# Tiles of zeros on TensorE ahead of the loop and in the drain of an audio tower

## The chip, the cores and the metric

The kernel runs on one core of a Trainium2 chip. The metric is the device time of the program in microseconds. The kernel before takes 2850.75 us, the median of three runs (2846.97 to 2855.18).

## The reference

The input is 64 signals of 20000 samples. Seven convolutions with 128 channels follow each other (kernel 10 stride 5, four times kernel 3 stride 2, twice kernel 2 stride 2), each with a layernorm over the channels and a gelu; 62 tokens per signal are left. Behind them stand a layernorm, a projection to 192 channels, an attention without softmax and a mixture of experts. Cut to what matters:

```python
h = x[:, None, :]
for w, g, b, s in zip(conv_ws, ln_gs, ln_bs, strides):
    h = gelu(layernorm_over_channels(conv1d(h, w, s), g, b))
h = layernorm(h) @ proj_w + proj_b                     # [64, 62, 192]
q, k, v = heads(layernorm(h) @ w_qkv + b_qkv)          # 12 heads of 16
h = h + (((q @ k.T) / 4.0) @ v) @ w_proj + b_proj
n = layernorm(h)                                       # two routers of 4 experts
common = expert(route_c, n)                            # gelu(n @ W1 + b1) @ W2 + b2
unique = expert(route_u, n)                            # only for tokens dropped by capacity
h = h + common + dropped * unique
```

## The kernel before

The signals are worked on in 32 pairs. TensorE, ScalarE, VectorE, GpSimd and SyncE each run a program of their own, written out by hand, and wait for each other on semaphores; every engine executes its program strictly in the order written.

**Ahead of the loop** TensorE waits for all weights (`load_w`), multiplies the centring matrix with the layer-0 weights, waits for VectorE (`w0_done`), makes two 128x128 products, and waits again. Then `samples(0, ...)` works out the layernorm of layer 0 for the first pair from a Gram matrix in three steps: "z" (product with the Gram matrix), "var" (variances) and "pbc" (broadcast of the inverse deviations), each with work on VectorE between. Eight calls of `l0_tile` compute layer 0 of the first pair; all eight write the same two PSUM banks, so tile k + 1 waits until ScalarE has taken tile k through its gelu (line 531). VectorE begins with a wait for `inited` and the weights.

**In the loop** `body(i)` runs the 16 convolution tiles of pair i (`conv`, line 1125), whose partial results are squared on ScalarE, summed over channels on TensorE (`colsum`, line 1139), turned into inverse deviations on VectorE by a Newton chain of eleven small operations, broadcast on TensorE (`bcast`, line 1152), multiplied on VectorE (line 696) and put through the gelu on ScalarE (line 541). Layer 0 of the next pair and the attention of pair i - 6 are woven in.

**The attention of one pair** is a chain of nine steps, `attention(p, k)`, k = 0 to 8, all in one PSUM bank: each is one to four products on TensorE and then a step on VectorE or ScalarE, and TensorE's step k + 1 waits for that. Lines 1165 (projection), 1168 (transposes, steps 1 and 7), 1171 and 1172 (q), 1175 and 1176 (k and v), 1179 and 1180 (k times v), 1185 and 1186 (times q), 1189 and 1190 (projection), 1192 and 1193 (router) are its matmuls. After steps 0 and 6 a layernorm runs on VectorE with one power on GpSimd.

**The drain** behind the loop finishes the pairs that are still under way. `drain_order()` gives one list that all engines follow: the small last layers of the pairs ("tap0", "rest", "square"), column sums ("sum", "old_sum"), broadcasts ("bcast", "old_bcast"), gelus, and the attention of the last six pairs, of which two run interleaved, in the banks `ps_a` and `ps_l0[:, 0, :]`. In rounds 1 to 4 a round is: step 0 of the newer pair, its small convolutions, step 4 of the older, the old sum, steps 5 (older), 1 (newer), 6 (older), the old broadcast, 2 (newer), 7 (older), 3 (newer), 8 (older). Behind the drain stands the routing, which needs the logits of all pairs, and then the experts' products (lines 1285, 1286 and 1295).

A matmul of float32 operands in the program is two MATMUL instructions in the trace, each with a weight load (PEld) of its own.

Of the kernel before, what the change touches and what calls it, by code (L numbers as in the profile page):

```python
# [15 lines left out]
P = 128  # L16
# [93 lines left out]
def audio_tower(nc, xt, w0, wc, aff, projw, projb, wqkv, bq, bkv, wproj, bproj, wr, br, w1, b1, w2, b2,  # L110
                ident, center, ones, onesq, gmask, rmask, vmask, amask, valid, bmask, tri, iota, ids, select, select0, partm,
                xs_dram, yc_dram, yu_dram, out):
    with ExitStack() as ctx:
        def sb(name, shape, dt=F32):
            return ctx.enter_context(nc.sbuf_tensor(name, shape, dt))

        def psum(name, shape):
            return ctx.enter_context(nc.psum_tensor(name, shape, F32))

        def sem(name):  # L120
            return ctx.enter_context(nc.semaphore(name))
# [3 lines left out]
        ps_l0 = psum("ps_l0", [P, 2, 512])  # L125
        ps_y = psum("ps_y", [P, 2, 512])
# [96 lines left out]
        h2_flat = h2[:].rearrange("p j n -> p (j n)")  # L223
        lg_flat = lg[:].rearrange("p j n -> p (j n)")

        load_w = sem("load_w")
        load_x = sem("load_x")
        inited = sem("inited")
# [113 lines left out]
        def drain_order():  # L342

            last = PAIRS - DEPTH
            out = []
            for d in range(OLD):
                p = last + d
                out.append(("att", (p, 0)))
                if d == 0:
                    out += [("tap0", (d, 10)), ("sum", 3), ("rest", (d, 10)), ("square", (d, 10))]  # L350
                    out += [("tap0", (d, 11)), ("rest", (d, 11)), ("square", (d, 11)), ("bcast", (3, 0)), ("bcast", (3, 1)),
                            ("gelu", (3, 0)), ("gelu", (3, 1)), ("att", (p, 1)), ("att", (p, 2)),
                            ("tap0", (d, 8)), ("rest", (d, 8)), ("square", (d, 8)), ("tap0", (d, 9)), ("rest", (d, 9)),
                            ("square", (d, 9)), ("old_sum", d), ("att", (p, 3)), ("old_bcast", (d, 0)), ("old_gelu", (d, 0)),
                            ("old_bcast", (d, 1)), ("old_gelu", (d, 1))]
                    continue
                for s in drains[d].slots:
                    out += [("tap0", (d, s)), ("rest", (d, s)), ("square", (d, s))]
                out += [("att", (p - 1, 4)), ("old_sum", d), ("att", (p - 1, 5)), ("att", (p, 1)), ("att", (p - 1, 6)),
                        ("old_bcast", (d, 1)), ("old_gelu", (d, 1)), ("att", (p, 2)), ("att", (p - 1, 7)), ("att", (p, 3)),  # L360
                        ("att", (p - 1, 8))]
            p = PAIRS - 1
            out += [("att", (p, 0)), ("att", (p - 1, 4)), ("att", (p - 1, 5)), ("att", (p, 1)), ("att", (p - 1, 6)), ("att", (p, 2)),
                    ("att", (p - 1, 7)), ("att", (p, 3)), ("att", (p - 1, 8))]
            return out + [("att", (p, k)) for k in range(4, ATT)]
# [246 lines left out]
        def _(dve):  # L612
# [6 lines left out]
                dve.wait_ge(dve_seq, base + links[0])  # L619


            dve.wait_ge(inited, 1)
            dve.wait_ge(load_w, 16 * N_WLOADS)
            for q in range(2):
# [417 lines left out]
        @block.tensor  # L1042
        def _(pe):
            mm = nc.tensor.matmul
            pe.wait_ge(load_w, 16 * N_WLOADS)

            last = mm(ps_a[:, 0:TAPS0], center_sb, w0_sb[:], start=True, stop=True)
            last.then_inc(w0_ps, 1)
            pe.wait_ge(w0_done, 1)
            mm(ps_a[:, 0:P], w0c, w0c, start=True, stop=True)  # L1050
            mm(ps_a[:, P:2 * P], w0c, id_sb[:], start=True, stop=True).then_inc(w0_ps, 1)
# [4 lines left out]
            def samples(i, what, G=None):  # L1056
                if what == "z":
                    pe.wait_ge(load_x, (i + 1) * (16 * XLOADS))
                    if not isinstance(i, int) or i:
                        pe.wait_ge(l0_gelu, i * 8)  # L1060
                    for h in range(2):
                        last = mm(ps_l0[:, h, 0:N], gram[:], xin[:, h, :], start=True, stop=True)
                    last.then_inc(z_ready, 1)
                elif what == "var":
                    pe.wait_ge(prod_done, i + 1)
                    if G is not None and (not isinstance(G, int) or G):
                        pe.wait_ge(newton, G * STEPS - (STEPS - 1))
                    for h in range(2):
                        for c in range(2):
                            last = mm(ps_v[64 * c:64 * c + 64, P:P + Q], vmask_sb[:, h, :], xnorm[:, h, c * Q:(c + 1) * Q],  # L1070
                                      start=(h == 0), stop=(h == 1))
                    last.then_inc(var_ready, 1)
                elif what == "pbc":
                    pe.wait_ge(newton0, i * STEPS + STEPS)
                    for h in range(2):
                        for c in range(2):
                            last = mm(ps_l0[:, h, c * Q:(c + 1) * Q], select0_sb[:, 2 * h + c, :],
                                      parts0.bitcast(BF16)[:, 1::2], start=True, stop=True)
                    last.then_inc(pbc_ready, 1)

            def l0_tile(i, k):
                h, u, g = L0_TILES[k]
                if k == 0:
                    pe.wait_ge(xn_ready, i + 1)
                else:
                    pe.wait_ge(l0_gelu, i * 8 + k)
                for a in range(2):
                    p0 = QUAD * (2 * g + a)
                    last = mm(ps_l0[:, a, 0:N], w0r[p0:p0 + 2 * TAPS0, u, :], xnorm[p0:p0 + 2 * TAPS0, h, :], start=True, stop=True)  # L1089
                last.then_inc(l0_ready, 1)  # L1090
# [105 lines left out]
            def body(i, with_old=True, with_next=True, with_att=True):  # L1196
                sums0 = False
                for what, k in order(with_old, with_next, with_att):
                    if what in ("tap0", "rest"):
                        if what == "tap0":  # L1200
                            need(i, k)
                        conv(i * NS + k, k % 2, k, int(what == "rest"))
                    elif what == "sum":
                        G = (i - 1 if k == 3 else i) * NG + k
                        colsum(G, 4 * G + 4, g=k, samples_too=i + 1 if k == 1 and with_next else None)
                    elif what == "bcast":
                        g, pair = k
                        G = (i - 1 if g == 3 else i) * NG + g
                        bcast(G, 2 * G + pair, g, pair)
                    elif what == "att":  # L1210
                        attention(i - DEPTH, k)
                    elif what == "l0":
                        l0_tile(i + 1, k)
                    elif what == "var":
                        samples(i + 1, what, i * NG)
                    elif what in ("z", "pbc"):
                        samples(i + 1, what)

            for what in ("z", "var", "pbc"):
                samples(0, what)  # L1220
            for k in range(8):
                l0_tile(0, k)
            body(0, with_old=False, with_att=False)
# [3 lines left out]
                body(j + DEPTH)  # L1227
            body(PAIRS - 1, with_next=False)
            for what, k in drain_order():
                if what == "att":  # L1230
                    attention(*k)
                elif what in ("tap0", "rest"):
                    d, s = k
                    if what == "tap0":
                        pe.wait_ge(gelu_done, drains[d].need[s])
                    S = drains[d].S + drains[d].slots.index(s)
                    conv(S, S % 2, s, int(what == "rest"), drains[d].mini)
                elif what == "sum":
                    G = NG * PAIRS - NG + k
                    colsum(G, 4 * G + 4, g=k)  # L1240
                elif what == "bcast":
                    g, pair = k
                    G = NG * PAIRS - NG + g
                    bcast(G, 2 * G + pair, g, pair)
                elif what == "old_sum":
                    colsum(drains[k].G, drains[k].S + len(drains[k].slots), sorted(s - 8 for s in drains[k].slots), 2)
                elif what == "old_bcast":
                    d, pair = k
                    bcast(drains[d].G, drains[d].before + drains[d].pairs.index(pair), 2, pair, [s - 8 for s in drains[d].slots])
# [165 lines left out]
```

## Time and profile before

| what | us |
|---|---|
| median of three runs | 2850.75 |
| the profiled execution's own time | 2848.68 |
| its span, first to last instruction | 2846.8 |
| TensorE busy in the span | 2589.0 (91%) |
| ScalarE busy | 1312.8 (46%) |
| VectorE busy | 1290.6 (45%) |
| stage ahead of the loop, first matmul to first convolution | 21.1 to 70.1 |
| drain, end of the loop's last matmul to the last router product | 2215.5 to 2363.0 |

Busy time is the time in which an engine's instructions run; the matmuls' ends are modelled, and a matmul's time includes its way through the array, so that matmuls that follow each other overlap. In the second part of the page the span is cut into 40 slices of about 71 us with one digit each, the busy share in tenths; the row PEclk is TensorE's granted clock in tenths of full speed. The clock has two levels, 2.4 GHz (1.0) and 1.2 GHz (0.5); a value between is a mean over a stretch.

### The profile page before, as it was taken

How to read it: one execution, taken by the hardware profiler on the slowest of the kernel's cores; microseconds unless marked ns; L12 is line 12 of the kernel's file. 1: busy time of each engine (PE TensorE's matmuls, PEld its weight loads, DVE VectorE, ACT ScalarE, POOL GpSimd, SP SyncE). 2: the span in 40 equal slices, each digit the busy share in tenths (PEclk: the TensorE clock that was granted, in tenths of full speed). 3: DMA queues.
4: the chain of work that ended last, by engine and by line, in shares of the span. 5: the costliest groups of instructions: out<-in, count | busy, mean ns of one | idle time of the engine just before them, and what ended most of it. 6: DMA issues, size and time to landing. Idle time of an engine off the chain costs nothing.

```text
span 2846.8 us, 46469 instructions
## 1 busy us (share of the span) xinstructions
PE 2589.0 (91%) x14824; PEld 1368.4 (48%) x14825; DVE 1290.6 (45%) x3529; ACT 1312.8 (46%) x2015; POOL 175.4 (6%) x206
## 2 busy tenths in 40 slices
PE   3999999999999999999999999999999782899960
PEld 1444444444444444444444444444444351889960
DVE  2344444444444444444444444444444344553341
ACT  1555555555555555555555555555555310223320
POOL 2000000000000000000000000000000003022322
PEclk7999999999999999999999999999999765899985
DMA  5000000000000000000000000000000005112212
GB/s 153 5 5 5 7 7 5 5 5 5 5 5 5 5 5 5 5 5 5 5 5 5 5 5 5 5 6 6 5 0 1 1 0 168 41 60 70 74 47 67
DMA packets 59572, 58.25 MB, mean 20 GB/s; under 512 B 12136, under 2 KB 55240, under 8 KB 59408
## 3 DMA queue, kind: packets, MB, share of 16 engines
q1 hardware_dynamic: 53392, 45.19, 5.8%
q0 software_dynamic: 6144, 12.59, 1.6%
q8 instruction: 21, 0.34, 0.1%
q14 instruction: 15, 0.12, 0.0%
HBM read 36.21 MB, written 21.53 MB: 20 GB/s over the span
## 4 chain that ended last, share of the span: by engine, by line
issue 83%; PE 11%; POOL 2%; DVE 1%; SPq 1%; DMA 1%; POOLq 0%; DVEq 0%; ACT 0%
PE ps_r L1295 4%; PE ps_y L1285 2%; PE ps_l L1285 2%; PE ps_y L1286 2%; PE ps_l L1286 1%; POOL pool L502 1%; SPq L416 0%; DMA pool<-in_w 0%; PE ps_a L1259 0%; PE ps_v L1275 0%; SPq L417 0%; POOL pool L467 0%; PE ps_v L1276 0%; DMA pool<-yu_dram,src 0%; POOL trs L478 0%
## 5 line engine op out<-in xcount | busy, mean ns | idle before, releaser
L1125 PE MATMUL ps_y<-pool 128*128 128x500 f32 (+2 forms) x3262 | 1434.9, 573 | 0.0
L1125 PEld LDWEIGHTS ps_y<-pool 128*128 128x128 f32 x3262 | 567.0, 191 | 576.9 <-issue 497.5
L537 ACT ACTIVATE pool<-ps_y 128x500 f32<-128x500 f32 (+1 forms) x521 | 305.9, 587 | 998.0 <-PE ps_y L1125 998.0
L696 DVE TENSOR_TENSOR pool<-pool,ps_r 128x1000 f32<-128x1000 f32 x262 | 312.9, 1194 | 451.3 <-PE ps_r L1152 450.2
L541 ACT ACTIVATE pool<-pool,aff_sb 128x1000 f32<-128x1000 f32 (+2 forms) x330 | 333.0, 1031 | 24.0 <-DVE pool L696 24.0
L531 ACT ACTIVATE pool<-ps_l,aff_sb 128x1000 f32<-128x1000 f32 x256 | 303.3, 1185 | 25.9 <-PE ps_l L1089 25.9
L538 ACT ACTIVATE pool<-ps_y 128x500 f32<-128x500 f32 (+1 forms) x521 | 302.9, 581 | 0.0
L1089 PE MATMUL ps_l<-pool 20*128 20x500 f32 x1024 | 284.5, 632 | 13.9 <-ACT pool L531 12.6
L657 DVE TENSOR_SCALAR pool<-ps_v 128x125 f32<-128x125 f32 (+1 forms) x165 | 48.8, 311 | 353.2 <-PE ps_v L1139 352.0
L478 POOL TENSOR_TENSOR trs<-tv,mhalf 128x1 f32<-128x1 f32 x64 | 35.4, 553 | 2309.1 <-DVE tv L711 2309.1
L1152 PEld LDWEIGHTS ps_r<-pool,select_sb 32*128 32x128 bf16 x2084 | 60.5, 92 | 217.9 <-issue 184.9
L1139 PEld LDWEIGHTS ps_v<-pool,onesq_sb 128*32 128x32 f32 x4168 | 107.7, 110 | 88.4 <-issue 84.0
L1139 PE MATMUL ps_v<-pool,onesq_sb 128*32 128x125 f32 (+1 forms) x4168 | 143.0, 273 | 1.0 <-ACT pool L537 0.7
L1295 PE MATMUL ps_r<-pool 128*128 x744 | 131.4, 327 | 0.0
L1152 PE MATMUL ps_r<-pool,select_sb 32*128 32x125 bf16 (+1 forms) x2084 | 106.5, 218 | 24.0 <-DVE pool L677 20.8
L1089 PEld LDWEIGHTS ps_l<-pool 20*128 20x128 f32 x1024 | 78.8, 188 | 97.8 <-ACT pool L531 47.3
L1295 PEld LDWEIGHTS ps_r<-pool 128*128 128x128 f32 x744 | 119.5, 190 | 1.4 <-issue 1.3
L604 ACT ACTIVATE pool<-ps_l 128x512 f32<-128x512 f32 (+1 forms) x62 | 30.4, 491 | 149.6 <-PE ps_l L1286 147.4
L604 ACT ACTIVATE pool<-ps_y 128x512 f32<-128x512 f32 (+1 forms) x62 | 30.4, 491 | 132.6 <-PE ps_y L1286 132.6
L1285 PE MATMUL ps_y<-pool 128*128 128x128 f32 x372 | 75.0, 284 | 6.6 <-DVE pool L974 6.6
L1286 PE MATMUL ps_y<-pool 65*128 65x128 f32 x372 | 74.3, 282 | 0.0
L1285 PE MATMUL ps_l<-pool 128*128 128x128 f32 x372 | 73.8, 280 | 0.6 <-DVE pool L974 0.6
(245 smaller groups left out, 2352.8 us busy)
## 6 DMA issues: line engine op xcount, KB each, us to landing
pool<-in_xt SPq DMA_DIRECT2D x480, 19.5 KB
xs_dram<-zrow SPq DMA_DIRECT2D x31, 192.0 KB, 2.8
pool<-xs_dram SPq DMA_DIRECT2D x62, 96.0 KB, 1.9
pool<-in_w SPq DMA_DIRECT2D x8, 576.0 KB
yc_dram<-pool SPq DMA_DIRECT2D x34, 96.0 KB
pool<-in_w SPq DMA_DIRECT2D x8, 384.0 KB
out_dram<-h SPq DMA_DIRECT2D x8, 372.0 KB
yu_dram<-pool SPq DMA_DIRECT2D x28, 96.0 KB
```

What stands on the lines that cost most here:

```text
L531: nc.scalar.activation(act0[:, r:r + 3:2, :, 0:Q], ps_l0[:, :, 0:N].rearrange("p a (b q) -> p a b q", b=2), ACT.Gelu, bias=aff_sb[:, 1, 0: ...
L537: nc.scalar.activation(sq[:, s % 4, 0:n], ps_y[:, bank, 0:n], ACT.Square).then_inc(sq_done, 1)
L538: nc.scalar.activation(ycp[:, 4 * half + s % 4, 0:n], ps_y[:, bank, 0:n], ACT.Identity).then_inc(ycopy_done, 1)
L541: return nc.scalar.activation(dst, src, ACT.Identity if layer == 7 else ACT.Gelu, bias=aff_sb[:, 1, layer:layer + 1], scale=aff_sb[:, 0, l ...
L696: tt(y, y, ps_r[:, :, 0:N], ALU.mult).then_inc(norm_done, 1)
L1089: last = mm(ps_l0[:, a, 0:N], w0r[p0:p0 + 2 * TAPS0, u, :], xnorm[p0:p0 + 2 * TAPS0, h, :], start=True, stop=True)
L1125: last = mm(ps_y[:, bank, at_s:at_s + n].rearrange("p (b q) -> p b q", b=2), wcv[:, TAP0[layer] + k, :], row, start=(k == 0), stop=(k == l ...
L1139: last = mm(ps_v[QUAD * j:QUAD * (j + 1), 0:w], onesq_sb[:, q, :], sq[:, j, q * w:(q + 1) * w], start=(q == 0), stop=(q == 3))
L1152: last = mm(ps_r[:, a, q * w:(q + 1) * w], select_sb[QUAD * j:QUAD * (j + 1), q, :], parts[QUAD * j:QUAD * (j + 1), 0:w].bitcast(BF16)[:, ...
L1285: mm(at_f, w1_cur[k][:, 0, f * P:(f + 1) * P], xt_ch[k][:, 0, :], start=True, stop=False)
L1286: last = mm(at_f, w1_cur[k][0:CB + 1, 1, f * P:(f + 1) * P], xt_ch[k][0:CB + 1, 1, :], start=False, stop=True)
L1295: last = mm(out_banks[k][:, 0:C2], hid[k][:, f, :], w2_all[:, bass.ds(e * (FC * C2) + f * C2, C2)], start=(f == 0), stop=(f == FC - 1))
```

## The change

A tile `idle_sb` of 128x128 float32 zeros is made by VectorE at the start of its program. TensorE gets a helper, `busy(n, bank)`, which multiplies that tile with itself n times into 128 columns of a PSUM bank that nothing reads at that time. It is called

- 10 times with n = 4 in a loop ahead of the wait for the weights,
- with 16 after the first product, in front of the wait for `w0_done`,
- with 4, 20 and 4 behind "z", "var" and "pbc" of the first pair,
- with 5 in the drain ahead of every attention step, column sum and old broadcast: 54 + 6 + 6 calls.

The last matmul of a call signals nothing; the next instruction of the program follows it in TensorE's order.

```diff
+        idle_sb = sb("idle_sb", [P, P])
+        idle_ready = sem("idle_ready")
...
+            nc.vector.memset(idle_sb[:], 0.0).then_inc(idle_ready, 1)
             dve.wait_ge(inited, 1)
...
+            def busy(n, bank):
+
+                for _ in range(n):
+                    mm(bank[:, 0:P], idle_sb[:], idle_sb[:], start=True, stop=True)
+
+            pe.wait_ge(idle_ready, 1)
+            with pe.Fori(0, 10):
+                busy(4, ps_y[:, 1, :])
             pe.wait_ge(load_w, 16 * N_WLOADS)
...
             last.then_inc(w0_ps, 1)
+            busy(16, ps_y[:, 1, :])
             pe.wait_ge(w0_done, 1)
...
-            for what in ("z", "var", "pbc"):
+            for what, n in (("z", 4), ("var", 20), ("pbc", 4)):
                 samples(0, what)
+                busy(n, ps_y[:, 1, :])
...
             for what, k in drain_order():
+                if what in ("att", "sum", "old_sum", "old_bcast"):
+                    busy(5, ps_l0[:, 1, :])
                 if what == "att":
```

TensorE's program from its start to the layer-0 tiles of the first pair, before (the names are the tiles written and read; `pool` is one large buffer that holds most of them; a row is one or several instructions of the program):

```order
L1047 MATMUL ps_a<-w_sb,pool 128x10
L1050 MATMUL ps_a<-pool 128x128
L1051 MATMUL ps_a<-id_sb,pool 128x128
L1062 MATMUL ps_l<-pool,gram 128x500 x2
L1070 MATMUL ps_v<-pool,vmask_sb 64x250 x4
L1077 MATMUL ps_l<-pool,select_sb 128x250 x4
L1089 MATMUL ps_l<-pool 128x500 x16
```

The same place in the changed program:

```order
L1052 MATMUL ps_y<-idle_sb 128x128 x4
L1055 REGISTER_ALU
L1055 COMPARE_AND_BRANCH
L1059 MATMUL ps_a<-w_sb,pool 128x10
L1052 MATMUL ps_y<-idle_sb 128x128 x16
L1063 MATMUL ps_a<-pool 128x128
L1064 MATMUL ps_a<-id_sb,pool 128x128
L1075 MATMUL ps_l<-pool,gram 128x500 x2
L1052 MATMUL ps_y<-idle_sb 128x128 x4
L1083 MATMUL ps_v<-pool,vmask_sb 64x250 x4
L1052 MATMUL ps_y<-idle_sb 128x128 x20
L1090 MATMUL ps_l<-pool,select_sb 128x250 x4
```

The order of the other rows is as it was; the zero tiles stand between them, and none among the layer-0 tiles. In the drain, TensorE's rows of the last round from step 1 of the newer pair to step 7 of the older, before:

```order
L1168 MATMUL ps_l<-id_sb,pool 128x128 x2
L1189 MATMUL ps_a<-pool 128x192
L1190 MATMUL ps_a<-pool 128x192
L1171 MATMUL ps_l<-pool 128x128
L1172 MATMUL ps_l<-pool 128x128
L1171 MATMUL ps_l<-pool 64x128
L1172 MATMUL ps_l<-pool 64x128
L1168 MATMUL ps_a<-id_sb,pool 128x128 x2
```

And now:

```order
L1181 MATMUL ps_l<-id_sb,pool 128x128 x2
L1052 MATMUL ps_l<-idle_sb 128x128 x5
L1202 MATMUL ps_a<-pool 128x192
L1203 MATMUL ps_a<-pool 128x192
L1052 MATMUL ps_l<-idle_sb 128x128 x5
L1184 MATMUL ps_l<-pool 128x128
L1185 MATMUL ps_l<-pool 128x128
L1184 MATMUL ps_l<-pool 64x128
L1185 MATMUL ps_l<-pool 64x128
L1052 MATMUL ps_l<-idle_sb 128x128 x5
L1181 MATMUL ps_a<-id_sb,pool 128x128 x2
```

Nothing changes places; five zero tiles stand ahead of every step. The lines of the changed kernel are higher by up to 16.

## Rows read from the trace of the kernel before

**Rows 1.** The page, its second part: busy tenths and granted clock in 40 slices.

```profile
PE   3999999999999999999999999999999782899960
PEclk7999999999999999999999999999999765899985
```

**Rows 2.** Windows: stretch, length, busy (instructions) per engine, granted clock, DMA share, GB/s.

```profile
43.50:70.10 26.60, 16.23 (x33) 4.03 (x33) 0.00 (x0) 9.58 (x8) 0.00 (x0) 0.50 0.13 33
...
2215.50:2363.00 147.50, 114.30 (x471) 68.61 (x470) 60.47 (x200) 33.43 (x78) 6.63 (x12) 0.65 0.00 1
```

**Rows 3.** Timeline, FFN products: start, length, engine, line, operation, count, [idle before].

```profile
2501.20 0.39 PE L1285 MATMUL ps_y<-pool 128*128 128x128 f32 x2
...
2503.66 0.39 PE L1286 MATMUL ps_y<-pool 65*128 65x128 f32 x2
...
2515.30 0.64 PE L1286 MATMUL ps_y<-pool 65*128 65x128 f32 x2
...
2517.86 0.64 PE L1286 MATMUL ps_y<-pool 65*128 65x128 f32 x2
```

**Rows 4.** Timeline of TensorE ahead of the loop.

```profile
27.59 0.80 PE L1050 MATMUL ps_a<-pool 128*128 128x128 f32 x2 [5.89 <-DVE credit L638]
...
30.04 3.69 PE L1062 MATMUL ps_l<-pool,gram 128*128 128x500 f32 x4 [1.23 <-DVE pool L643]
...
41.21 1.01 PE L1077 MATMUL ps_l<-pool,select_sb 128*128 128x250 bf16 x4 [5.06 <-DVE pool L677]
...
43.52 2.04 PE L1089 MATMUL ps_l<-pool 20*128 20x500 f32 x4 [1.29 <-DVE pool L704]
...
70.09 7.50 PE L1125 MATMUL ps_y<-pool 128*128 128x500 f32 x12
```

**Rows 5.** Timeline, the same kinds of step at full clock, in the loop.

```profile
77.42 1.84 PE L1062 MATMUL ps_l<-pool,gram 128*128 128x500 f32 x4
...
79.10 6.04 PE L1125 MATMUL ps_y<-pool 128*128 128x500 f32 x14
...
103.42 1.11 PE L1089 MATMUL ps_l<-pool 20*128 20x500 f32 x4
```

**Rows 6.** Timeline, attention steps of the drain at full clock.

```profile
2243.04 0.91 PE L1175 MATMUL ps_a<-pool 128*128 128x384 f32 x2
...
2243.89 0.91 PE L1176 MATMUL ps_a<-pool 64*128 64x384 f32 x2
...
2260.42 0.30 PEld L1179 LDWEIGHTS ps_a<-pool 128*128 128x128 f32 x2
...
2264.59 0.59 PE L1189 MATMUL ps_a<-pool 128*128 128x192 f32 x2 [0.15 <-ACT pool L522]
...
2265.12 0.59 PE L1190 MATMUL ps_a<-pool 64*128 64x192 f32 x2
...
2325.30 0.49 PE L1171 MATMUL ps_a<-pool 128*128 128x128 f32 x2
...
2326.49 0.43 PE L1172 MATMUL ps_a<-pool 64*64 64x128 f32 x2
```

**Rows 7.** Waits of TensorE in the drain: total us, times, longest us.

```profile
PE ps_l L1165 <- ACT nout L541: 3.5, 1, 3.5
PE ps_l L1168 <- DVE pool L713: 3.4, 3, 2.6
PE ps_r L1152 <- DVE pool L696: 3.2, 2, 1.8
...
PE ps_a L1165 <- ACT nout L541: 2.7, 1, 2.7
```

**Rows 8.** Timeline of the drain, an attention step at half clock.

```profile
2267.05 0.80 PE L1171 MATMUL ps_l<-pool 128*128 128x128 f32 x2
```

## The prediction

> **What bounds the kernel now.** I began with the page: TensorE is busy at 9 tenths or more in nearly every slice between the first and the FFN, at a granted clock of 9 tenths of full speed or more; only the first slices and four slices from about 2200 us on show less [rows 1]. So the loop in the middle is bound by TensorE's own stream, and the change leaves that loop alone. What it touches are two stretches, which I then took apart by the windows view and the timeline.
>
> Ahead of the loop the eight layer-0 tiles run from 43.5 to 70.1 us, with TensorE busy 16.23 of 26.60 us at clock 0.50 [rows 2]. The drain behind the loop runs from 2215.5 to 2363.0 us, 147.5 us, with TensorE busy 114.30 us at a mean clock of 0.65 [rows 2]. There are two levels, 0.5 and 1.0, so 0.65 is full speed for 30% of the drain and half speed for 70%. The drain therefore has two kinds of loss: 33 us in which TensorE waits, and 80 us of work at half speed. After the drain the routing and the FFN follow in series, so a microsecond won or lost in either stretch moves the end by as much.
>
> **The change ahead of the loop.** TensorE gets 40 zero tiles before the weights are there, then 16, 4, 20 and 4 behind four steps; VectorE gets one memset, which runs while it would wait for the weights. The price of a tile: one 128x128x128 float32 product is two passes. In the FFN, where tiles of one shape follow each other, the twelve products of one expert tile start from 2501.20 to 2503.66 us at full clock, eleven steps of 0.224 us; at half clock, from 2515.30 to 2517.86 us, six steps of 0.427 us [rows 3].
>
> - 40 tiles: 9.0 us at full clock, 17.1 at half. TensorE's first matmul, which waits for the weights, ends at 27.59 - 5.89 = 21.7 us [rows 4], so they are covered by the wait for the weights either way. If the loop's branch cost over 1 us an iteration the cover would go; nothing in the trace shows such a branch alone.
> - 16 tiles: 3.6 or 6.8 us, in a wait of 5.89 us. 20 tiles: 4.5 or 8.5 us, in one of 5.06. The last 4: 0.9 or 1.7 us, in one of 1.29 [rows 4]; the first 4 stand before the wait for VectorE's product of the same shape, so in about as much. At full clock all of it is hidden; at half clock throughout, it sticks out by 0.9 + 0.4 + 3.4 + 0.4 = 5.1 us. That is the upper end of this part.
>
> What they can give back, if the clock is full by 27.6 us: the gram products 3.69 to 1.84 us; the first layer-0 tile 2.04 to 1.11 [rows 4, 5]; the pair of 128x128 products ahead of them and the broadcast, 1.01 us at half clock, by some 0.4 each (an estimate: the same ratio on all but the end of the last matmul). Together 1.85 + 0.93 + 0.8 = 3.6 us. The other seven layer-0 tiles would give 7 x 0.93 = 6.5 us more and the first 12 convolution passes 7.50 - 12 x 0.43 = 2.3 us (14 passes took 6.04 at full clock) [rows 4, 5], but only if the clock stays up through a stage in which TensorE has no zero tiles. I count these at nothing: in this stage TensorE is busy 61% of the time and the clock stayed at half for all 26.6 us [rows 2]; at full clock it would be busy 1.11 of about 2.4 us, which is less. And in the drain the clock fell within some 6 us of attention steps, as the next part shows. So I take -3.6 us, with ends at -12.4 and +5.1.
>
> **The change in the drain.** 54 attention steps, 6 column sums and 6 old broadcasts each get 5 tiles: 66 groups, 330 tiles. I work out the drain as TensorE's stream at full clock plus the waits that stay.
>
> - Zero tiles: 330 x 0.224 = 73.8 us. The other end: where shapes change, products stand farther apart, 0.40 us on average in the attention step of four products [rows 6]; were zero tiles like that, 132 us. A group repeats one shape, so the FFN row is nearest.
> - Real work at full clock. Steps 4, a sum, 5, 1 and 6 ran from 2260.42 to 2265.71 us at full clock, 4.9 us without their two short waits and the end of the last matmul; step 2 takes 1.55 us, step 3 takes 1.7 [rows 6]. Steps 0, 7 and 8 and one broadcast are an estimate, 1.8 us together, from step 6, whose pair of 192 columns takes 0.53 [rows 6]. That is 9.95 us a round, six rounds 59.7; a second sum and three more broadcasts in the first round 1.7. The convolutions: 24 passes of 500 columns at 0.42 us are 10.1, and the small layers' 12 passes of 248 and 26 of 124 columns by proportion 5.2. Sum 76.7 us.
> - How a group starts and what it does to the step behind it: behind a step of another shape the first weights cannot load early (up to 0.19 us, 12.5 us in all), but the following step, which mostly begins with the zero tile's shape, loses the same start of its own. I take nothing, with -6 and +12.5 as ends.
> - Waits that stay. In a round, TensorE's waits for the Newton chain, the layernorm and ScalarE have two or three groups of 1.1 us between cause and use, and vanish. Five are not covered in full [rows 7]: 2.7 for the first output less one group, 1.5; of the 3.2 for VectorE's product, 1.4 with no group before it and 0.6 of the other; 3.5 less one group, 2.3; and the last layernorm's 2.6 less one group, 1.4. Sum 7.2 us.
>
> Drain after: 73.8 + 76.7 + 7.2 = 157.7 us against 147.5, **10.2 us longer**. Seen the other way: the clock gives back 114.3 - 76.7 = 37.6 us, the zero tiles fill 33.2 - 7.2 = 26 us of waits, and they cost 73.8. What is late next is TensorE itself: it is in order, so a group that is longer than the wait behind it delays that step, and in the middle rounds nearly every one is. The waits have room for 26 us of tiles, and 74 are put in.
>
> This needs the clock to stay full. The zero groups are half of the stream and repeat the dense FFN pattern, at which the page shows 9 tenths [rows 1], so I take full. The trace warns: from 2260.4 us the attention steps started at full clock with waits under 1 us, and at 2267.05 the two passes that take 0.49 us at full clock take 0.80 [rows 6, 8]. TensorE that is merely not idle does not hold the clock.
>
> The Trainium skill (TensorE: Matmul & The Clock Gate, section Why this matters for your kernels) has it that avoiding long idle gaps between matmul bursts keeps the clock up. These rows differ: the clock fell with no such gap. By the page's rule the layer-0 stage, whose waits are 1.3 us, would keep the clock, and the first part would come out at rival one's -12.4 us.
>
> **Sum.** The profiled execution took 2848.7 us (span 2846.8 and 1.9 around it). 2848.7 - 3.6 + 10.2 = 2855.3. It lies 2.1 us under the median of the three runs; on that median, 2850.75 + 6.6 = 2857 us.
>
> **Rivals.**
> 1. Faster: the clock, once up, holds through the layer-0 tiles and the first convolutions, -12.4 us, and the groups' starts come out at their good end, drain 151.7 us, +4.2. Net -8.2: 2843 us; with all but 3 us of the waits filled as well, 2839, which I give it. For it: only idle gaps of 1.3 us there. Against: rows 8, and the same stage at half clock never rose.
> 2. Slower: the low-use attention steps between the groups pull the clock down for part of the drain. Work at half clock takes about 1.9 times as long (0.427 against 0.224 us a tile), so each tenth of the 150 us of stream that runs at half adds some 14 us: at one tenth 2871, at two tenths 2885. It decides from the first 2 us on, since the forecast stands that near the bound. For it: rows 8. Against: half of the stream is dense.
> 3. The change doesn't do what it says: zeros do not lift the clock. Then tiles cost 330 x 0.427 = 141 us, the real work 1.9 x 76.7 = 146, waits near 4: drain 291 us, +143.5, and +5.1 ahead: about 2999. Against: every long dense stretch in the trace is at full clock, and nothing shows that values matter.
>
> **How the numbers follow.** A measurement of this kernel tells 0.3%, 8.6 us, from no change: faster is under 2842.2, slower over 2859.3. Forecast 0.48 (own range 2849 to 2866: 0.02 faster, 0.33 same, 0.13 slower), rival one 0.22 (0.19 faster, 0.03 same), rival two 0.25 (0.01, 0.02, 0.22), rival three 0.05 (slower). So faster 0.22, same 0.38, slower 0.40. The range 2841 to 2880 leaves out the far end of rival one, the upper half of rival two and rival three.
>
> **What would show it.** In the changed profile: the gram product near 1.84 us and the later layer-0 tiles at 2.04 (1.1 would be rival one); zero tiles 0.22 us apart; the drain's granted clock over 0.95 and its length near 158 us, with TensorE idle under 10 us in it. A drain clock of 0.9 or less is rival two. Zero tiles closer than 0.2 us, or a drain under 145 us, would make the forecast wrong.

## The result and the profile after

The changed kernel takes 2860.11 us (median of seven runs, 2856.46 to 2862.29) against 2848.71 for the kernel before beside it on the same chip: 1.0035 times as long, 95% interval 1.0023 to 1.0047, or 11.4 us more. Forecast were 6.6 us more, 2857 us, in a range of 2841 to 2880.

The profiled executions, stage by stage (the weights' arrival lies in the first row):

| stage | before, us | after, us | difference |
|---|---|---|---|
| start to first convolution | 70.1 | 65.7 | -4.4 |
| first convolution to the loop's last matmul | 2145.4 | 2144.7 | -0.7 |
| drain | 147.5 | 161.0 | +13.5 |
| behind the drain | 483.8 | 486.9 | +3.1 |
| span | 2846.8 | 2858.3 | +11.5 |

The page's two TensorE rows, beside [rows 1]: the clock's 7 6 in the two slices that make up most of the drain has become 9 9, and TensorE's 7 8 there 9 9, yet the drain is longer. The 6 8 that is left stands where 5 8 stood, in the drain's last 13 us and the routing behind it.

```profile
PE   6999999999999999999999999999999992899960
PEclk7999999999999999999999999999999996899985
```

Windows of the changed kernel, columns as in [rows 2]: the layer-0 tiles, the drain, and four stretches of the drain.

```profile
43.00:66.00 23.00, 14.09 (x29) 3.62 (x30) 0.00 (x0) 8.45 (x8) 0.00 (x0) 0.54 0.16 44
2210.44:2371.40 160.96, 154.15 (x1130) 125.94 (x1130) 61.67 (x201) 34.38 (x78) 6.63 (x12) 0.98 0.00 1
...
2220.00:2230.00 10.00, 8.32 (x53) 6.37 (x52) 2.74 (x3) 4.51 (x7) 0.00 (x0) 0.83 0.00 0
2230.00:2240.00 10.00, 10.00 (x84) 6.53 (x82) 4.03 (x14) 2.13 (x4) 0.00 (x0) 1.00 0.01 2
2240.00:2250.00 10.00, 7.64 (x37) 4.77 (x38) 4.23 (x11) 3.28 (x5) 0.56 (x1) 0.83 0.00 0
...
2260.00:2371.40 111.40, 110.05 (x810) 93.27 (x808) 42.06 (x144) 18.23 (x48) 5.52 (x10) 1.00 0.00 1
```

TensorE is busy 154 of 161 us where it was busy 114 of 147.5, at 0.98 of full speed in place of 0.65. The layer-0 stage has kept its half clock. In the drain the clock dipped twice, in the two stretches at 0.83, a mean of its two levels.

TensorE's timeline ahead of the loop, beside [rows 4]:

```profile
1.13 12.02 PE L1052 MATMUL ps_y<-idle_sb 128*128 128x128 f32 x80 [1.13 <-DVE idle_sb L624]
20.68 0.60 PE L1059 MATMUL ps_a<-w_sb,pool 128*128 128x10 f32 x2 [7.54 <-DMA br_sb<-in_br]
21.13 5.26 PE L1052 MATMUL ps_y<-idle_sb 128*128 128x128 f32 x32
27.18 0.49 PE L1063 MATMUL ps_a<-pool 128*128 128x128 f32 x2 [0.79 <-DVE credit L641]
...
29.12 1.94 PE L1075 MATMUL ps_l<-pool,gram 128*128 128x500 f32 x4 [1.23 <-DVE pool L646]
...
40.46 1.11 PE L1102 MATMUL ps_l<-pool 20*128 20x500 f32 x4 [0.40 <-DVE pool L707]
44.20 1.64 PE L1102 MATMUL ps_l<-pool 20*128 20x500 f32 x4 [2.63 <-ACT pool L533]
47.11 2.04 PE L1102 MATMUL ps_l<-pool 20*128 20x500 f32 x4 [1.28 <-ACT pool L533]
...
65.70 6.69 PE L1138 MATMUL ps_y<-pool 128*128 128x500 f32 x12
```

The 40 tiles are done by 13.15 us and 7.54 us of the wait for the weights remain; the gram product takes 1.94 us where it took 3.69, the first layer-0 tile 1.11 where it took 2.04. Then ScalarE's first gelu keeps TensorE waiting for 2.63 us, the clock falls, and from the third tile on all is as before. The kernel before has the same wait at its second tile:

```profile
48.19 2.04 PE L1089 MATMUL ps_l<-pool 20*128 20x500 f32 x4 [2.63 <-ACT pool L531]
```

A piece of the drain's last round in the changed kernel, and TensorE's waits in the whole drain (total us, times, longest us):

```profile
2349.08 1.28 PE L1052 MATMUL ps_l<-idle_sb 128*128 128x128 f32 x10
2350.20 0.49 PE L1202 MATMUL ps_a<-pool 128*128 128x192 f32 x2
2350.62 0.59 PE L1203 MATMUL ps_a<-pool 64*128 64x192 f32 x2
2351.14 1.38 PE L1052 MATMUL ps_l<-idle_sb 128*128 128x128 f32 x10
2352.36 0.39 PE L1184 MATMUL ps_l<-pool 128*128 128x128 f32 x2
2352.67 0.49 PE L1185 MATMUL ps_l<-pool 64*128 64x128 f32 x2
...
2353.81 1.38 PE L1052 MATMUL ps_l<-idle_sb 128*128 128x128 f32 x10
```

```profile
PE ps_l L1178 <- ACT nout L543: 2.2, 1, 2.2
PE ps_r L1165 <- DVE pool L699: 1.6, 2, 1.4
PE ps_a L1178 <- ACT nout L543: 1.4, 1, 1.4
PE ps_l L1181 <- DVE pool L716: 1.3, 1, 1.3
PE ps_r L1165 <- DVE pool L680: 0.3, 1, 0.3
```

A group of five holds TensorE for 1.12 us behind a transpose, which has the zero tile's shape (2349.08 to 2350.20), and for 1.22 us behind other steps (2351.14 to 2352.36). No row of this piece has a wait: TensorE has become the limit here. Of the drain's waits 6.8 us are left, nearly all at the five places that the prediction named [rows 7].

### The profile page after: what moved, and what is told of

Read it like the earlier page. It is cut to its first block, busy times and chain, and to the rows that moved or that the text cites. A ratio compares the mean times of both kernels' runs of the same rounds, so it can differ in the third digit from the quotient of the medians.

```text
span 2858.3 us, 48147 instructions
## 1 busy us (share of the span) xinstructions
PE 2647.1 (93%) x15652; PEld 1447.1 (51%) x15653; DVE 1292.6 (45%) x3530; ACT 1314.7 (46%) x2015; POOL 176.4 (6%) x206
## 4 chain that ended last, share of the span: by engine, by line
issue 83%; PE 11%; POOL 2%; SPq 1%; DVE 1%; DMA 1%; POOLq 0%; DVEq 0%
PE ps_r L1311 4%; PE ps_y L1301 2%; PE ps_l L1301 2%; PE ps_y L1302 2%; PE ps_l L1302 1%; POOL pool L504 1%; SPq L418 1%; DMA pool<-in_w 0%; PE ps_a L1275 0%; SPq L419 0%; PE ps_v L1291 0%; POOL pool L469 0%; PE ps_v L1292 0%; DMA pool<-yu_dram,src 0%; POOL trs L480 0%
## 5 line engine op out<-in xcount | busy, mean ns | idle before, releaser
L533 ACT ACTIVATE pool<-ps_l,aff_sb 128x1000 f32<-128x1000 f32 x256 | 303.7, 1186 | 25.5 <-PE ps_l L1102 25.5
L1052 PE MATMUL ps_l<-idle_sb 128*128 128x128 f32 x660 | 90.6, 285 | 0.0
L1052 PEld LDWEIGHTS ps_l<-idle_sb 128*128 128x128 f32 x660 | 80.2, 194 | 9.1 <-issue 7.5
```

The lines of the kernel that those rows point to most:

```text
L533: nc.scalar.activation(act0[:, r:r + 3:2, :, 0:Q], ps_l0[:, :, 0:N].rearrange("p a (b q) -> p a b q", b=2), ACT.Gelu, bias=aff_sb[:, 1, 0: ...
L1052: mm(bank[:, 0:P], idle_sb[:], idle_sb[:], start=True, stop=True)
```

## The experiments

All times are in us. The ratio is to the kernel before, measured beside each, with its 95% interval. The first convolution's start (from the start of the span), the drain's length and its granted clock are from each kernel's profiled execution.

| kernel | first conv. at | drain | its clock | median | ratio |
|---|---|---|---|---|---|
| the change | 65.7 | 161.0 | 0.98 | 2860.11 | 1.0035 [1.0023, 1.0047] |
| e1 tiles ahead only | 66.1 | 146.2 | 0.67 | 2847.08 | 0.9992 [0.9984, 1.0001] |
| e2 tiles in the drain only | 70.8 | 158.0 | 1.00 | 2861.06 | 1.0041 [1.0028, 1.0054] |
| e3 two tiles a step | 65.1 | 138.2 | 0.89 | 2837.17 | 0.9954 [0.9942, 0.9966] |
| e8 ten tiles a step | 65.7 | 227.7 | 1.00 | 2927.22 | 1.0277 [1.0262, 1.0292] |
| e7 transposes | 66.2 | 141.3 | 0.89 | 2837.60 | 0.9964 [0.9952, 0.9976] |
| e11 memset, no tiles | 70.0 | 147.6 | 0.65 | 2850.10 | 1.0003 [0.9994, 1.0012] |
| e4 layer-0 tiles too | 61.4 | 161.0 | 0.98 | 2852.13 | 1.0015 [1.0002, 1.0027] |
| e5 tiles by wait | 73.6 | 120.6 | 1.00 | 2825.72 | 0.9901 [0.9880, 0.9921] |
| e6 and one elsewhere | 72.9 | 124.1 | 1.00 | 2827.33 | 0.9921 [0.9905, 0.9936] |
| e10 e5's drain alone | 66.2 | 120.6 | 1.00 | 2820.34 | 0.9902 [0.9885, 0.9919] |
| e9 e5 with a longer cover | 60.9 | 120.6 | 1.00 | 2813.37 | 0.9874 [0.9857, 0.9890] |

**The two halves.** e1 leaves the drain's tiles out, e2 those ahead of the loop.

```diff
 e1:
-                if what in ("att", "sum", "old_sum", "old_bcast"):
-                    busy(5, ps_l0[:, 1, :])
 e2:
-            with pe.Fori(0, 10):
-                busy(4, ps_y[:, 1, :])
...
-            busy(16, ps_y[:, 1, :])
...
-                busy(n, ps_y[:, 1, :])
```

> The zero tiles ahead of the loop stay, those of the drain are taken out. Theory (two separate terms, ahead -5.2 us by the changed profile, drain +13.4): the first convolution at about 65.7 us instead of 70.1, the drain as before at 147 to 148 us with clock 0.65, and 5 us less than before: about 2844 us, ratio 0.998. Rival (what is won ahead is waited for again later, in the loop or at the weight transfers of the routing, and the whole loss of the change stands elsewhere): no change against before, ratio 1.000.

> The zero tiles of the drain stay, those ahead of the loop are taken out. Theory (TensorE's own stream of 74 us of tiles fills the drain): first convolution at 70 us, drain 160 to 162 us at clock over 0.95, about 13 us more than before: 2862 us, ratio 1.0047. Rival (the 3 us that the changed kernel takes longer behind the drain belong to the drain's tiles too): ratio 1.006 with the stretch behind the drain longer by 3 us here as well.

Measured: 2.3 us less and 11.7 us more, against 2849.38 for before. So the loss is the drain's. In the profile e1 brings the first convolution forward by 4.0 us; over eleven runs its interval just reaches 1. In e2 the drain stayed at full clock throughout:

```profile
2214.98:2373.00 158.02, 151.14 (x1130) 123.88 (x1130) 61.59 (x200) 34.12 (x78) 6.63 (x12) 1.00 0.00 1
```

That makes 158.0 us, 3.0 less than in the changed kernel with the same stream. The waits were the same too. First the changed kernel at the place of its second dip, then e2 there:

```profile
2241.81 1.38 PE L1052 MATMUL ps_l<-idle_sb 128*128 128x128 f32 x10
2245.36 0.56 PE L1178 MATMUL ps_l<-pool,nout 128*128 128x192 f32 x2 [2.16 <-ACT nout L543]
2245.76 5.91 PE L1138 MATMUL ps_y<-pool 128*128 128x500 f32 x16
```

```profile
2245.20 1.38 PE L1052 MATMUL ps_l<-idle_sb 128*128 128x128 f32 x10
2248.73 0.56 PE L1175 MATMUL ps_l<-pool,nout 128*128 128x192 f32 x2 [2.15 <-ACT nout L543]
2249.13 4.22 PE L1135 MATMUL ps_y<-pool 128*128 128x500 f32 x16
```

Behind a wait of 2.16 us the sixteen small convolution passes took 5.91 us, behind one of 2.15 they took 4.22: 1.7 us for one dip. The other dip lies at the tiles from 2222.62 us on, behind a wait of 1.39 us; that group took 2.29 us to the next step's start instead of 1.22. In e2 the same step waited 1.38 us and its group took 1.22. Whether a wait of this length is followed by a fall of the clock thus differs between two executions of the same stream of instructions.

**The price of a tile.** e3 has two and e8 ten tiles ahead of each of the 66 steps.

```diff
 e3:
-                    busy(5, ps_l0[:, 1, :])
+                    busy(2, ps_l0[:, 1, :])
 e8:
-                    busy(5, ps_l0[:, 1, :])
+                    busy(10, ps_l0[:, 1, :])
```

> The changed kernel with 2 zero tiles in place of 5 ahead of each step of the drain. If TensorE's stream is the bound and the clock holds with two: 99 us less... the tiles cost 132 x 0.224 = 29.6 us in place of 73.8, some waits come back (15 us in place of 7), so the drain takes about 125 us and the kernel some 36 us less than the changed one: about 2824 us, 0.991 of before. Rival (two tiles are too few to hold the clock among the attention steps): clock 0.6 to 0.8 in the drain, drain 145 to 165 us, kernel 2843 to 2863 us.

> The changed kernel with 10 tiles in place of 5 ahead of each step of the drain. If TensorE's stream at 0.224 us a tile is the bound: 330 x 0.224 = 74 us more less the 7 us of waits that are left, 67 to 74 us: 2927 to 2934 us, drain 228 to 235 us. Rival (the tiles are partly hidden even now): less than 60 us more.

e8's drain is 69.7 us longer than e2's, also at full clock. Its waits come to 3.0 us where e2 has 6.9, so 330 tiles cost 73.6 us, 0.223 each. Its groups:

```profile
2400.47 2.50 PE L1052 MATMUL ps_l<-idle_sb 128*128 128x128 f32 x20
2402.80 0.33 PE L1198 MATMUL ps_a<-pool 128*128 128x64 f32 x2
```

Ten tiles hold TensorE for 2.33 us, which is 2.24 and 0.09 once for the group; five held it for 1.12 and 0.10. So a group's start does not grow with its size. e3 fell between its two expectations, because the clock did. Windows of its drain:

```profile
2210.00:2230.00 20.00, 15.85 (x98) 10.97 (x97) 7.50 (x21) 8.45 (x15) 0.55 (x1) 0.74 0.00 1
2230.00:2250.00 20.00, 15.32 (x88) 8.72 (x87) 7.21 (x18) 5.40 (x9) 0.00 (x0) 0.76 0.00 1
2250.00:2270.00 20.00, 18.03 (x111) 12.52 (x110) 7.96 (x28) 5.76 (x14) 1.11 (x2) 0.90 0.00 1
2270.00:2290.00 20.00, 18.87 (x106) 15.54 (x106) 9.88 (x33) 3.64 (x10) 1.10 (x2) 0.83 0.00 0
2290.00:2348.60 58.60, 54.30 (x340) 41.12 (x340) 28.65 (x102) 10.47 (x31) 3.87 (x7) 1.00 0.00 1
```

With two tiles a step the long waits of the first 80 us stay partly open and the clock goes up and down; in the last 58 us it is full with TensorE idle 4.3 us. Two tiles bring most of the clock at half the expense (groups of 40 us in all against 81 in the changed kernel): 12 us faster than before.

**Does the kind of work matter?** e7 puts five transposes of the zero tile, one pass each, in the place of five products of two passes.

```diff
-                    busy(5, ps_l0[:, 1, :])
+                    for _ in range(5):
+                        nc.tensor.transpose(ps_l0[:, 1, 0:P], idle_sb[:], id_sb[:])
```

> The changed kernel with 5 transposes of the zero tile in place of 5 products ahead of each step of the drain: one pass each, so 330 x 0.112 = 37 us at full clock, about what e3_drain_2 spends. If a pass is a pass for the clock: drain as in e3_drain_2, 138 us with clock near 0.9, kernel about 2837 us. Rival (by the Trainium skill, TensorE: Matmul & The Clock Gate, Part 4, transposes do not count as work of TensorE in the same way): clock 0.5 to 0.65 in the drain, tiles at 0.21 us, 70 us, drain 190 to 210 us, kernel about 2895 us.

A group of five takes 0.60 us, about that of two products in e3 (0.55), and the drain came out close to e3's in length (3.1 us longer) and like it in clock:

```profile
2211.24:2352.50 141.26, 126.39 (x800) 91.84 (x800) 61.37 (x201) 33.30 (x78) 6.61 (x12) 0.89 0.00 1
```

The Trainium skill (TensorE: Matmul & The Clock Gate, section Part 4: PE-mode transpose) states that TensorE's transposes do not count as busy in the same way and that the full clock does not engage for them. By that rule e7's drain should have stayed near 0.65. Here 0.89 was granted, as with products of the same duration, so the trace differs.

**What lies behind the drain.** e11 keeps the memset and TensorE's wait for it, and leaves out every zero tile.

```diff
-            with pe.Fori(0, 10):
-                busy(4, ps_y[:, 1, :])
...
-            busy(16, ps_y[:, 1, :])
...
-                busy(n, ps_y[:, 1, :])
...
-                if what in ("att", "sum", "old_sum", "old_bcast"):
-                    busy(5, ps_l0[:, 1, :])
```

> The memset and TensorE's wait for it stay, all zero tiles are left out: TensorE's stream is that of the kernel before. Open is the stretch behind the drain, 483.8 us in the one profile of before and 486.9 in that of the changed kernel, though nothing in it was changed. Theory A: this stretch varies from run to run, 483.8 to 490.2 us over all profiles so far, and the change has no part in it: first convolution at 70 to 71 us, drain 146 to 148, behind it anywhere from 484 to 490, time within 0.2% of before, interval around 1.000. Theory B: the added tile and its memset move the later program (code or memory) and cost some 3 us behind the drain: 1.001 with the stretch at 486 to 488.

The stretch took 487.2 us in its profile, as long as in the changed kernel, with no zero tile in the program. That alone does not tell the two theories apart: the ratio of 1.0003 has theory B's 1.001 within its interval. But e1, e6 and e8 have the added tile and its memset too, and there the stretch took 484.2, 483.8 and 484.7 us; over the thirteen profiles it lies between 483.8 and 490.2 without order. So the 3.1 us of the first table are within what one execution differs from another, and nothing ties them to the zero tiles; with a single profile of before, a small part of them is not excluded. The routing's longest wait for a count (L1275 in the changed kernel) varies from 25.2 us before to 32.0 in e9, but it does not follow the stretch: 28.5 in e6 with 483.8, 25.5 in e7 with 486.8. What varies stays open.

**Tiles only where TensorE waits.** e4 adds five tiles behind each layer-0 tile. e5 takes e4 and gives the drain 160 tiles instead of 330, ahead of the 32 steps that wait, each group about as long as that wait; e6 puts one tile ahead of every other step as well.

```diff
 e4:
             for k in range(8):
                 l0_tile(0, k)
+                busy(5, ps_y[:, 1, :])
 e5, besides:
+            FILL = {("att", (26, 0)): 8, ("bcast", (3, 0)): 3, ("bcast", (3, 1)): 6, ("att", (26, 2)): 11,
...
             for what, k in drain_order():
-                if what in ("att", "sum", "old_sum", "old_bcast"):
-                    busy(5, ps_l0[:, 1, :])
+                n = FILL.get((what, k), 0 if what in ("att", "sum", "old_sum", "old_bcast") else 0)
+                busy(n, ps_l0[:, 1, :])
 e6, in place of that line of e5:
+                n = FILL.get((what, k), 1 if what in ("att", "sum", "old_sum", "old_bcast") else 0)
```

> The changed kernel with 5 zero tiles also behind each of the first pair's eight layer-0 tiles, 1.1 us in a wait of 1.28. If dense tiles between hold the clock there: the layer-0 tiles take 1.1 us in place of 2.04, and the first convolution starts at about 59 us instead of 65.7 and runs at full clock at once: 7 to 8 us less than the changed kernel, about 2852 us. Rival (tiles that use 20 of 128 rows let the clock fall even so): the tiles take 2.1 us each at half clock and stick out by 0.9 us eight times, 5 to 7 us more than the changed kernel.

> Ahead of the loop as in e4_layer0. In the drain the tiles stand only ahead of the 32 steps that TensorE would wait for at full clock, as many as that wait holds (estimates from the rows of waits: 2 to 12 a step, 160 tiles instead of 330), and none ahead of the other steps. If TensorE's stream is the price and the clock holds: tiles 160 x 0.224 = 36 us, real work 76, hardly a wait: drain about 115 us in place of 160.9; kernel 46 + 8 us less than the changed one, about 2807 us, 0.985 of before. Rival (steps without tiles between them let the clock fall): drain 125 to 150 us with a clock of 0.7 to 0.9, kernel 2815 to 2840.

> As e5_fit0, with one tile also ahead of each attention step, column sum and old broadcast that has none there (196 tiles). If the clock holds in both, it is slower than e5_fit0 by 36 tiles, 8 to 9 us (drain 121 us, kernel about 2813 us); if single tiles are what keeps the clock, it is the faster of the two.

The drain of e5 is 26.9 us shorter than before, at a clock of 1.00. e6's drain, with 36 tiles more, is 3.5 us longer at the same clock: once the waits are covered, the clock needs no tiles between steps that do not wait. The 36 groups of one tile took 10.2 us in e6's profile, but TensorE's waits are 2.7 us shorter than in e5 and the steps 4.0, or 0.11 for each added group. That fits the prediction's argument that a step behind a group loses a start of its own, and is why e6's drain grew by less than the 8 to 9 us that were expected.

The layer-0 stage ran at 1.11 us a tile in e4's profile, though the second tile still waited (its row, and below it the window of the stage):

```profile
44.77 1.11 PE L1102 MATMUL ps_l<-pool 20*128 20x500 f32 x4 [1.32 <-ACT pool L533]
...
41.03:61.39 20.36, 19.04 (x112) 11.95 (x113) 0.00 (x0) 10.68 (x9) 0.00 (x0) 1.00 0.31 85
```

In e5's it did not. TensorE there in e5:

```profile
41.21 1.38 PE L1052 MATMUL ps_y<-idle_sb 128*128 128x128 f32 x10
43.91 1.11 PE L1102 MATMUL ps_l<-pool 20*128 20x500 f32 x4 [1.32 <-ACT pool L533]
44.95 2.50 PE L1052 MATMUL ps_y<-idle_sb 128*128 128x128 f32 x10
47.38 2.04 PE L1102 MATMUL ps_l<-pool 20*128 20x500 f32 x4
```

and the stretch from 44.95 us to the first convolution, with TensorE busy all the time at half clock:

```profile
44.95:73.64 28.69, 28.69 (x96) 18.56 (x95) 0.00 (x0) 8.30 (x7) 0.00 (x0) 0.50 0.07 15
```

e5's six runs fell into two groups, 2811 us (two) and 2825 to 2828 us (four, the profiled one among them). e4 and e6, whose layer-0 stage has the same instructions, did so too: nine runs of e4 at 2848.6 to 2854.3 us and two at 2864.3 and 2865.3, one of e6 at 2815.1 and five at 2826.5 to 2831.0. The wait of 1.32 us is what ScalarE's table load leaves behind five tiles:

```profile
41.38 1.28 ACT L533 ACT_TABLE_LOAD   x1 [41.38 <-PE ps_l L1102]
```

In e4's profile the clock stayed full behind the same wait, so the wait alone does not decide. Two further kernels ask whether it matters:

```diff
 e9, from e5:
-                busy(5, ps_y[:, 1, :])
+                busy(11 if k == 0 else 5, ps_y[:, 1, :])
 e10, from e5:
                 l0_tile(0, k)
-                busy(5, ps_y[:, 1, :])
```

> As e5_fit0 (160 tiles in the drain, ahead of the steps that wait; five tiles behind each layer-0 tile), but eleven tiles behind the first layer-0 tile, whose wait for ScalarE is some 2.6 us with five tiles counted in. Theory A: in the profiled run of e5 the clock fell in the 1.32 us that were left of that wait and could not rise again; covered, every run takes the course with layer-0 tiles of 1.11 us: first convolution at 61 to 62 us, drain 120 to 122, about 2811 us, 0.986 of before, no run near 2826. Theory B: that gap is not what decides; the stage still falls to half in some runs, with a first convolution at 73 to 74 us and times in two groups, 2811 and 2826.

> As e5_fit0 in the drain, but no zero tiles in the layer-0 stage, as in the changed kernel. Theory A: the layer-0 stage runs at half clock with 2.04 us a tile as in the changed kernel, first convolution at 65 to 66 us, drain 120 to 122: changed kernel less 40 us, 2818 to 2820, 0.988 to 0.990, in one group of runs, between e5's two. Theory B: the two groups of e5 come from the drain and not from the layer-0 stage: two groups here too, 15 us apart.

e10's four runs form one group, 2818.8 to 2823.1, between e5's two, and e4 has the two groups with the changed kernel's drain; so the two courses come from the layer-0 stage. e9's four form one as well, 2810.5 to 2815.0, and its profile has no wait behind the first tile and no half clock:

```profile
40.49 1.11 PE L1102 MATMUL ps_l<-pool 20*128 20x500 f32 x4 [0.40 <-DVE pool L707]
41.53 2.72 PE L1052 MATMUL ps_y<-idle_sb 128*128 128x128 f32 x22
44.23 1.11 PE L1102 MATMUL ps_l<-pool 20*128 20x500 f32 x4
45.27 1.38 PE L1052 MATMUL ps_y<-idle_sb 128*128 128x128 f32 x10
```

```profile
40.49:60.86 20.37, 20.37 (x125) 13.29 (x126) 0.00 (x0) 10.69 (x9) 0.00 (x0) 1.00 0.32 93
```

Of the 23 runs of e4, e5 and e6, 12 took the fast course; at that rate four out of four would come about by chance about once in 13 times. That covering the gap keeps every run on the fast course is supported, not settled. e9 has the lowest median of all: 1.26% under before, 46.7 us under the changed kernel by the medians; e5's two fast runs are as fast.

## Why the prediction was right, and where its sizes were off

**Ahead of the loop**, forecast -3.6 us, measured -5.1 to the drain's start. The gram product and the first layer-0 tile came out at 1.94 and 1.11 us, where 1.84 and 1.11 were taken. What was counted at nothing gave the rest: the second layer-0 tile 0.4 us (its first half was still fast) and the first twelve convolution passes 0.8 (7.50 to 6.69); and the weights' first product started 0.4 us earlier by the profile (20.68 against 21.09), which is not the tiles' doing: it waits for a DMA, and in e11, without tiles, it started at 20.19. The tiles that follow stayed at 2.04 us, as the step on rows 2 had it. With e1 the runs give 2.3 us, with 0 at the edge of the interval. Rival one is out, and so is rival three, since the zero tiles did lift the clock.

**The drain**, forecast 157.7 us, measured 161.0, and 158.0 in e2. The forecast is for full clock, and e2 is the execution in which the clock stayed full: zero tiles at 0.223 us (forecast 0.224), waits 6.9 us (7.2). For the groups' starts the prediction took nothing, since a group would take over the start that its following step loses. The rows bear this out: the group of five lasts about 1.22 us, 66 x 0.1 = 6.6 us over the forecast's tiles; the real work is then what is left, 158.0 - 66 x 1.22 - 6.9 = 70.6 us, 6.1 under the forecast's 76.7. Step 2 for instance takes 1.45 us in the piece of the last round (2352.36 to 2353.81), where 1.55 was taken, and in e6 36 groups of one tile made the steps 4.0 us shorter. That the two cancel was only argued beforehand, and came out to 0.5 us.

**What was mis-sized** is the term "This needs the clock to stay full. [...] so I take full": in the changed kernel's profile two dips in the first 40 us cost 3.0 us (161.0 - 158.0). They are rival two in small, and not where it put them: it blamed the sparse attention steps between the groups, while the dips follow waits of 1.4 and 2.2 us that the tiles do not cover (a third, of 1.43 us at 2213.18, was not followed by one). From 2260 us on, with half the stream attention steps and waits few, the granted clock is 1.00.

**The sum**, forecast +6.6, measured +11.4: 1.5 less from the part ahead, 3.3 more from the drain, and 3.1 from the stretch behind, which differs by up to 6.4 us between the profiles. So the near hit is in part luck: the errors ahead and in the drain have opposite signs, and the last term is chance as far as is known. By the prediction's own line of 2859.3 us the measured 2860.11 is just on the slower side, to which it gave 0.40. The forecast's reason for the sign stands: in e2 the real work is 114.3 - 70.6 = 43.7 us shorter, by the clock and some 6 us of starts, and the waits 33.2 - 6.9 = 26.3, 70.0 together (forecast 37.6 and 26), and the groups cost 66 x 1.22 = 80.5 (forecast 73.8). The experiments confirm it from both sides, since 132 tiles make the kernel faster than before, 160 in the right places much more so, and 660 slower by 2.8%.

**The rule weighed in the prediction.** The Trainium skill (TensorE: Matmul & The Clock Gate, section Why this matters for your kernels) advises to avoid long idle gaps. The prediction held that rows 8 speak against it, and took the waits of the layer-0 stage for 1.3 us; it overlooked the 2.63 us ahead of the second tile, the one behind which the clock fell after the change. For that stage it was half right: after the change the tiles with 1.28 us of wait ran at half clock, but with the waits filled (e9), or all but 1.32 us of them (e4), the stage ran at full clock for all of its 20.4 us. Yet no gap is not enough once the clock is down: in e5 TensorE was busy without a break for 28.69 us at 0.50.

## What to carry to other kernels

Filler on an in-order engine is priced by the engine's own stream: count the waits that it can fill, place it there and size each group to its wait, for what goes beyond that delays the work behind it: five more tiles in each group cost their full 0.22 us apiece (e8), while 36 single tiles ahead of other steps lengthened the drain by only 3.5 us, part of them in waits (e6). Here the same idea loses 11 us with five tiles ahead of every step and wins 28 us with half as many placed by the waits (e10), and 35 with the layer-0 stage covered as well (e9). When the aim is the clock, look first for the one uncovered wait behind which it falls, a table load of ScalarE for instance, and give that one the longest cover; that this was what made e9 the fastest is supported here, not settled.

## What the runs showed of the hardware that was not expected

- The clock took two courses in one stage. With five tiles behind each layer-0 tile TensorE ran 28.69 us at 0.50 without being idle (e5), or the whole stage of 20.36 us at 1.00 (e4), with the same instructions and the same wait of 1.32 us behind the first tile; nearly half of the time goes to products with 20 rows. What keeps it down is open.
- The same wait of about 2.15 us was followed by a dip of the clock in one execution and by none in another (5.91 and 4.22 us for the same passes).
- A transpose counted for the clock like a product of the same duration (0.89 in e7 and in e3).
- The 32 passes of the tiles at 21.13 us took 5.26 us, 0.33 us a tile and so between the two speeds, though 80 passes had run from 1.13 to 13.15 us: the granted clock was 1.00 from 9.00 to 13.15 us and 0.50 from 21.13 to 24.00, so it fell within the 7.54 us of wait for the weights. What the 40 tiles buy was not tried by itself.
